# Layer 3's output products: two weight parts in one product of 512 columns, two halves of PSUM added to X

## The diff under test

The weight parts of one head now lie side by side (`[P, 16, PARTS, D]`). For each head one product takes parts 0 and 1 together, 512 columns into both halves of `o_ps`, and a second takes part 2 into the first half. At the end of a batch VectorE adds both halves to X, one after the other, with a drain between. The cuts of the weights write to the new places.

```diff
-            wparts = sb("wparts", [P, PARTS, 16, D], BF16)
+            wparts = sb("wparts", [P, 16, PARTS, D], BF16)
...
             def half(t, h):
-                return t[:, 8 * h:8 * h + 8, :].rearrange("p k n -> p (k n)")
+                return t[:, 8 * h:8 * h + 8, :]
...
                         for h in range(4):
-                            for p in range(PARTS):
-                                mm = nc.tensor.matmul(o_ps[:, 0:D], catq[:, u % 2, h, :], wparts[:, p, 4 * u + h, :],
-                                                      start=(u == 0 and h == 0 and p == 0),
-                                                      stop=(u == U - 1 and h == 3 and p == PARTS - 1))
+                            w = wparts[:, 4 * u + h, :, :].rearrange("p k n -> p (k n)")
+                            nc.tensor.matmul(o_ps[:, :], catq[:, u % 2, h, :], w[:, 0:2 * D],
+                                             start=(u == 0 and h == 0), stop=False)
+                            mm = nc.tensor.matmul(o_ps[:, 0:D], catq[:, u % 2, h, :], w[:, 2 * D:3 * D],
+                                                  start=False, stop=(u == U - 1 and h == 3))
                         mm.then_inc(multiplied, 1)
...
-                                nc.scalar.copy(half(wparts[:, p, :, :], h), half(wproj, h)).then_inc(part_taken, 1)
+                                nc.scalar.copy(half(wparts[:, :, p, :], h), half(wproj, h)).then_inc(part_taken, 1)
...
                         dve.wait_ge(multiplied, at_batch(b, U, U))
-                        v.scalar_tensor_tensor(cols(self.X, b), o_ps[:, 0:D], out_scale[:, 0:1], cols(self.X, b),
-                                               ALU.mult, ALU.add).then_inc(added, 1)
+                        for h in range(2):
+                            mm = v.scalar_tensor_tensor(cols(self.X, b), o_ps[:, h * D:h * D + D], out_scale[:, 0:1],
+                                                        cols(self.X, b), ALU.mult, ALU.add)
+                            if h == 0:
+                                v.drain()
+                        mm.then_inc(added, 1)
...
-                                out = half(wproj if p == 0 else wparts[:, 2, :, :], h)
-                                v.tensor_tensor(out, half(wproj, h), half(wparts[:, p, :, :], h),
+                                out = half(wproj if p == 0 else wparts[:, :, 2, :], h)
+                                v.tensor_tensor(out, half(wproj, h), half(wparts[:, :, p, :], h),
                                                 ALU.subtract).then_inc(part_left, 1)
```

## The program it belongs to

```python
ln_out = _ln(hidden_states, ln_w, ln_b)
q = _ln(_fp8_linear_pertensor(ln_out, wq, wq_scale, q_in_scale).reshape(b, s, g, hpg, d), qln_w, qln_b)
k = _ln(_fp8_linear_pertensor(ln_out, wk, wk_scale, k_in_scale).reshape(b, s, g, d), kln_w, kln_b)
v = _fp8_linear_pertensor(ln_out, wv, wv_scale, v_in_scale).reshape(b, s, g, d)
core = _gqa(q, k, v).reshape(b, s, nh * d)
...
xout = _gqa(qx, kx, vx).reshape(b, s, nh * d)
cat = jnp.concatenate([core, xout], axis=-1)
catq = _div_clamp_fp8(cat, proj_smooth)
return jnp.einsum('bsi,oi->bso', catq, wproj) * (proj_in_scale * proj_w_scale)
```

## Baseline

| | |
|---|---|
| median of 3 runs | 3493.5 us (3491.2 to 3496.01) |
| the profiled execution | 3501.14 us, span 3499.4 us |
| TensorE matmul busy | 2560.8 us (73%) |
| VectorE busy | 1863.7 us (53%) |
| ScalarE busy | 1345.3 us (38%) |
| GpSimd busy | 1082.6 us (31%) |
| output products of `a3o` and `a3x` | 113.2 and 104.2 us busy, 768 products each |

### Its profile

How to read it: one execution, slowest core, us unless ns; L and a number is a source line. 1 busy time by engine, 2 the same in 40 slices (tenths; PEclk the granted TensorE clock), 3 DMA queues, 4 the chain that set the end, 5 groups by cost and what they waited for, 6 DMA issues and landing times. The chain is left out here.

```text
span 3499.4 us, 47265 instructions
## 1 busy us (share of the span) xinstructions
PE 2560.8 (73%) x15433; PEld 1875.3 (54%) x15498; DVE 1863.7 (53%) x3603; ACT 1345.3 (38%) x3093; POOL 1082.6 (31%) x990
## 2 busy tenths in 40 slices
PE   3886236737999767579367767766888886699998
PEld 2332123323877534367256656655666764578776
DVE  4764786547123335233477777765667675332332
ACT  0665334600112135211366666565666664111111
POOL 4440006310000343120265665534645452410000
PEclk9998557958579868789689989998999998799999
DMA  3332004400500124200200000011000001100001
GB/s 96 93 95 83 25 1 131 134 23 2 215 18 0 35 63 129 93 16 1 85 1 0 0 0 0 1 37 35 3 4 4 3 1 59 52 9 1 1 1 25
DMA packets 83449, 137.77 MB, mean 39 GB/s; under 512 B 19744, under 2 KB 63072, under 8 KB 78048
## 3 DMA queue, kind: packets, MB, share of 16 engines
q1 hardware_dynamic: 83296, 135.79, 12.5%
HBM read 76.44 MB, written 23.72 MB: 29 GB/s over the span
## 5 line engine op out<-in xcount | busy, mean ns | idle before, releaser
L476 DVE TENSOR_REDUCE a_mraw<-a_first_ps 128x4 f32<-128x1024 f32 (+1 forms) x256 | 309.2, 1220 | 129.5 <-PE a_first_ps L326 129.3
L383 ACT ACTIVATE a_et<-a_second_ps 128x1024 f32<-128x1024 f32 x256 | 262.4, 1025 | 162.9 <-PE a_second_ps L344 160.8
L1425 DVE TENSOR_TENSOR f3e_gated<-f3e_silu,f3e_u_ps 128x512 f32<-128x512 f32 x96 | 65.9, 687 | 305.3 <-PE f3e_s_ps L1376 203.4
L1406 ACT ACTIVATE f3e_silu<-f3e_g_ps 128x512 f32<-128x512 f32 x96 | 57.4, 598 | 397.3 <-PE f3e_g_ps L1363 397.3
L1385 PE MATMUL f3e_y_ps<-f_w,f3e_hidden 128*128 128x256 f32 x768 | 181.4, 380 | 1.9
L361 PE MATMUL a_o_ps<-a_et,a_vt 128*32 128x256 f32 x2048 | 169.9, 405 | 10.3 <-ACT a_osb L412 9.0
L344 PE MATMUL a_second_ps<-a_qs,a_ks 64*128 64x256 bf16 (+2 forms) x896 | 118.5, 299 | 57.2 <-ACT a_et L383 53.2
L1385 PEld LDWEIGHTS f3e_y_ps<-f_w,f3e_hidden 128*128 128x128 f32 x768 | 146.6, 191 | 18.4 <-DVE f3e_hidden L1428 1.2
L2691 ACT ACTIVATE a3x_weights<-a3x_s_ps,a3x_nmax 128x128 f32<-128x128 f32 x256 | 90.7, 369 | 157.1 <-DVE a3x_nmax L2817 157.1
L326 PE MATMUL a_first_ps<-a_ks,a_qs 64*128 64x256 bf16 (+2 forms) x1280 | 124.3, 269 | 33.8 <-DVE a_mraw L476 19.7
L2691 ACT ACTIVATE a3o_weights<-a3o_s_ps,a3o_nmax 128x128 f32<-128x128 f32 x256 | 90.8, 369 | 133.9 <-DVE a3o_nmax L2817 133.8
(11 more groups left out here) (541 smaller groups left out, 6872.8 us busy)
## 6 DMA issues: line engine op xcount, KB each, us to landing
f1w_w<-in_f_w SPq DMA_DIRECT2D x16, 1216.0 KB, 6.9
a_qs<-a_parts SPq DMA_DIRECT2D x144, 128.0 KB, 2.4
a_od<-a_osb SPq DMA_DIRECT2D x16, 1024.0 KB, 4.0
a_ks<-a_parts SPq DMA_DIRECT2D x96, 128.0 KB, 2.4
f_w_raw<-in_f_w SPq DMA_DIRECT2D x25, 256.0 KB, 2.7
a_zr<-a_zd SPq DMA_DIRECT2D x24, 256.0 KB, 3.5
a_oc<-a_od SPq DMA_DIRECT2D x64, 64.0 KB
a_od<-a_osb SPq DMA_DIRECT2D x8, 512.0 KB, 3.0
```

Source lines behind the costliest of these rows:

```text
L383: self.nc.scalar.activation(self.et[:, g % self.WAVES_HELD, :, :], self.second_ps[:, :, :], ACT.Exp, scale=self.scale).then_inc(self.e_rea ...
L476: v.tensor_reduce(out, self.first_ps[:, g % 2, :, :].rearrange("p u (c n) -> p u c n", n=N), AX.X, ALU.max).then_inc(self.max_taken, 1)
```

## Timing with the edit

Slower: a run takes 0.67% more time than it did.

The changed kernel takes 3516.09 us in the median of 6 runs (3513.1 to 3520.38), the kernel before 3492.86 us in as many (3487.8 to 3496.1): a ratio of 1.0067, 95% interval 1.0054 to 1.008, or 23.2 us slower (18.9 to 27.9).

A forecast was written before the change was run, and what follows sets the result against it. No engine is full; each batch is a serial chain across TensorE, VectorE and ScalarE. 17.6 us of add delay, less about 3 us of products and some given back, makes +13 us: 3506.5 us, range 3499 to 3513.

The forecast's parts named there:

- The add's own delay: VectorE at batch end: second add waits for first (0.48 us) and drain (0.08), maximum 0.55 us later, 32 batches, 17.6 us.
- the 48 waits for a maximum in the cross pass: Cross pass, ScalarE's exponential: said to have the same wait for the maximum as the own pass (3.27 us), 48 times.
- What later work does with the delay: VectorE after the maximum: everything of the batch stands behind the 0.55 us, some given back where it meets less of GpSimd's.
- Giving back: VectorE's later work in both passes: meets less of GpSimd's, returning an unsized part of the 17.6 us.
- The products' gain: TensorE, layer 3's passes: fewer weight loads and starts save an estimated 0.03 us a unit, at most 4 us, about 3 counted.

## Afterwards

### Why the prediction was wrong

The direction was right and the size was not: 3506.5 us with a range to 3513 was forecast, 13 us more than before; 3516.09 us was measured, 23.2 us more. The main cause of the loss is the second add of PSUM into X on VectorE. With that add left out, and the joined products kept, the kernel took 3489.2 us, a ratio of 0.9994 to the kernel before; with two adds put into the kernel before, and its products left as they were, 3515.26 us, the whole loss. The add costs its own time, and about as much again because it pushes later work of VectorE into work of GpSimd.

- *The add's own delay, 0.55 us a batch and 17.6 us in the sum: right.* The maximum of the next batch starts 0.97 us after the first add instead of 0.40, 0.57 us later. Before the change the add stood right in front of that maximum on VectorE, and ScalarE sat idle for the maximum's result. With the drain between, the second add starts 0.57 us after the first, which takes 0.48. Ahead of the second normalising, slack takes back 0.13 us of the delay in every second batch of the own pass, and 0.01 in the others. One row was misread without harm: the 48 waits for a maximum in the cross pass are about three in each of its 16 batches; the wait for the first unit's, the one that the add delays, is one of the three and about 3.0 us long.
- *What later work does with the delay: the step that failed.* The forecast took it that VectorE's later work would meet less of GpSimd's, and gave some of the 17.6 us back. In fact the first thing that the delay met made it about twice as long. GpSimd's centering starts from the variance, which is ahead of the add, so its train of operations stays where it was while VectorE's chain moves. In the kernel before, the second normalising of every second batch of the own pass started in the gap between two of GpSimd's operations and took 0.69 us; 0.44 us later it starts inside the next one and takes 1.30 us. In the other batches, and in the cross pass, it had started late in an operation, 0.62 us or more into its 1.04, and taken 0.73 to 0.96 us, and it grows by about 0.61 us too. When GpSimd's train was moved back by one 0.38 us operation, the normalising took 0.69 and 0.83 us again, and the changed kernel went from 3516.09 to 3507.33 us although it did more. In that run the two passes took 564.4 and 512.2 us from first add to last, 14 us more than before the change; in the changed kernel 571.7 and 516.7 us, 26 us more. So moving the train took away 12 of the 26 us. That is not a clean division between the add's own time and the collision, as in the cross pass of that run the normalising was also shorter than in the kernel before (0.69 and 0.75 us against 0.75 and 0.95). The other way round, the same operation put into the kernel before lengthened the normalising from 0.69 and 0.83 us to 0.94 and 1.40 in the own pass, and the kernel took 3500.13 us instead of 3491.21.
- *Giving back: right in one pass only, and smaller than what was added.* In the cross pass two roundings later in the batch, 0.37 and 0.67 us before, take 0.29 and 0.30 us after, since they now start behind GpSimd's last operations; the delay there shrinks from 1.30 to 0.85 us. In the own pass that place was free of GpSimd before as well, and nothing comes back. The lines of the cross pass, first before and then after:

```profile
2674.47 0.37 DVE L2220 TENSOR_SCALAR a3x_cat<-a3x_cat 128x512 bf16<-128x512 bf16 x1 [0.68 <-ACT a3x_cat L2730]
2674.65 0.78 POOL L2542 TENSOR_TENSOR a3x_ctx_parts<-a3x_ctxs,a3x_ctx_parts 128x256 fp32r<-128x256 f32 x1
2674.91 0.67 DVE L2222 TENSOR_SCALAR a3x_cexponent<-a3x_cat 128x512 int16<-128x512 int16 x1
...
2683.97 1.17 POOL L2542 TENSOR_TENSOR a3x_ctx_parts<-a3x_ctxs,a3x_ctx_parts 128x256 fp32r<-128x256 f32 x1
...
2685.22 0.29 DVE L2220 TENSOR_SCALAR a3x_cat<-a3x_cat 128x512 bf16<-128x512 bf16 x1 [0.67 <-ACT a3x_cat L2731]
2685.59 0.30 DVE L2222 TENSOR_SCALAR a3x_cexponent<-a3x_cat 128x512 int16<-128x512 int16 x1
```

- *The products' gain, at most 4 us and about 3 in the sum: not there.* The 0.03 us a unit behind it was an estimate that no row gave. The Trainium skill's page "TensorE: Matmul & The Clock Gate", section "Wait — 56ns, not 53.3ns?", gives the spacing of products at 2.4 GHz as the columns over the clock plus about 2.5 ns; an estimate by it is 1.31 us for twelve and 1.30 for eight, and the trace agrees that next to nothing is saved.

The profile before had what was needed. The rounding operations of VectorE beside GpSimd's centering took 1.0 to 1.1 us there and 0.29 to 0.43 us elsewhere, so that VectorE's operations stretch beside GpSimd's could be seen; and in every second batch of the own pass the normalising started 0.01 us ahead of the end of an operation of GpSimd and 0.16 us ahead of the next. A chain that so exactly hits a gap has no room for 0.5 us. The rows that the forecast was worked out from end 7 us ahead of this place.

The Trainium skill's page "SBUF — State Buffer", section "SBUF: two separate sides", says of the ports that VectorE and GpSimd share that a VectorE instruction with two inputs in SBUF and a GpSimd instruction that reads SBUF exclude each other there, and that the one that starts first holds the ports to its end. The traces agree for the centering: the normalising has two such inputs, and in the changed kernel and in the kernel before with GpSimd's train moved it ended 0.55 us after GpSimd's operation in whose time it had started, while GpSimd's next one took 1.49 and 1.30 us instead of 1.04. They don't agree for every operation of GpSimd: the first normalising of a batch runs inside GpSimd's power operation on 128x24 elements (4.18 us) and takes 0.69 us all the same.

### What to carry to other kernels

Joining matmuls that stream the same number of columns gained next to nothing here, where weight loads were already hidden (1.47 us a unit against 1.48), and a second accumulator has to be added up by somebody: see first who does that, and what stands behind it on that engine. Where VectorE and GpSimd work side by side, a delay on one of them need not be passed on as it is; lay the two trains of operations over each other, shift one by the delay, and look at which operations then start inside one of the other's. The profile shows the time lost there as a longer operation (1.30 us instead of 0.69), not as a wait for GpSimd, so the list of waits doesn't name it.

### What the runs showed of the hardware

In all six traces of layer 3's two passes a normalising of 128x512 elements that started within the first 0.86 us of an operation of GpSimd's centering, 1.04 us long, ended 0.54 or 0.55 us after that operation's end, wherever in it it had started, 330 times without an exception: 0.29 us in (changed kernel, own pass, 1.30 us long), 0.23 us in (changed kernel, cross pass, 1.36 us), 0.65 us in (one more operation on GpSimd in the kernel before, own pass, 0.94 us), 0.85 us in (kernel before, cross pass, 0.73 us). Undisturbed it takes 0.69 us. The lines of the changed kernel's cross pass:

```profile
2673.57 1.04 POOL L2524 TENSOR_TENSOR a3x_raw<-a3x_raw,a3x_dev 128x512 f32<-128x512 f32 x1
2673.80 1.36 DVE L2825 TENSOR_TENSOR a3x_weights<-a3x_weights,a3x_inv_total 128x512 f32<-128x512 f32 x1
2674.57 1.49 POOL L2520 TENSOR_TENSOR a3x_raw<-a3x_raw,a3x_mu 128x512 f32<-128x512 f32 x1
```

Where it started in the first operation of GpSimd's own rounding, 2.12 us long, it ended 0.55 us behind that too. But GpSimd's power operation did not hold it up: in each trace 30 normalisings, the first of their batches, started 2.5 to 3.5 us into this operation of 4.2 us and took 0.69 us. Two lines of the kernel before:

```profile
2117.54 4.18 POOL L2512 TENSOR_TENSOR a3o_dev<-a3o_var,a3o_minus_half 128x24 f32<-128x24 f32 x1 [7.55 <-DVE a3o_var L2813]
...
2120.47 0.69 DVE L2824 TENSOR_TENSOR a3o_weights<-a3o_weights,a3o_inv_total 128x512 f32<-128x512 f32 x1 [0.19 <-issue]
```

The maximum (a reduction from PSUM) and the statistics took 0.68 and 0.87 us a task beside GpSimd's operations, as they do elsewhere.
